# Mixture-of-experts layer after attention: ranks of the first batch one step earlier, another refill rule for the row slots, shared slices between the last expert tiles, and final sums by VectorE

**Profiler page.** The page is one execution under the profiler, slowest core; times in us unless marked ns, Lnnn a source line. Parts: engine busy times, 40 slices in busy tenths (PEclk is TensorE's granted clock), DMA queues, the critical chain, the costliest instruction groups (busy, mean ns, idle before and its releaser), DMA issues.

```text
span 295.9 us, 5574 instructions
## 1 busy us (share of the span) xinstructions
PE 262.9 (89%) x1661; PEld 234.7 (79%) x1661; DVE 163.7 (55%) x467; ACT 137.0 (46%) x352; POOL 135.0 (46%) x161
## 2 busy tenths in 40 slices
PE   0989998998999979979999849999999999799971
PEld 0968787886898966968999848888887878599961
DVE  0567477897678597546796412323232323228964
ACT  0265356764665554454232314666665656423400
POOL 8313136743423323277677601555655655607200
PEclk9999999999999999979999998999999999989987
DMA  6999700000000007983245635365555555259232
GB/s 205 394 377 334 54 1 3 1 0 2 0 0 3 0 0 236 392 317 109 93 146 179 199 111 140 111 162 169 171 154 149 160 155 160 83 187 394 89 142 71
DMA packets 28110, 41.81 MB, mean 141 GB/s; under 512 B 6993, under 2 KB 20818, under 8 KB 27826
## 3 DMA queue, kind: packets, MB, share of 16 engines
q1 hardware_dynamic: 22032, 24.23, 27.9%
q0 software_dynamic: 3792, 10.43, 9.7%
q10 hardware_dynamic: 2258, 6.82, 6.6%
HBM read 24.82 MB, written 18.77 MB: 147 GB/s over the span
## 4 chain that ended last, share of the span: by engine, by line
PE 65%; DVE 10%; SPq 7%; DMA 7%; issue 4%; ACT 4%; POOL 1%; DVEq 0%; ACTq 0%
PE quad L742 12%; PE quad L683 11%; PE result L562 9%; PE result L754 6%; PE quad L539 6%; PE result L697 4%; SPq L303 3%; PE turned L736 3%; SPq L300 3%; DMA expert_bufs<-tokens_by_expert 3%; DMA attn_w<-in_wk 2%; DMA results<-expert_bufs 2%; PE turned L553 2%; DVE probs L1078 2%; PE result L609 2%
## 5 line engine op out<-in xcount | busy, mean ns | idle before, releaser
L465 POOL DMA_INDIRECT results<-expert_bufs x47 | 45.0, 958 | 45.2 <-ACT expert_bufs L977 45.2
L742 PE MATMUL quad<-we_sb,expert_bufs 128*128 x188 | 49.7, 388 | 0.0
L401 POOL TENSOR_TENSOR probs<-probs,srec 128x616 f32<-128x616 f32 x16 | 19.5, 1216 | 60.8 <-DVE srec L1092 60.8
L1366 DVE TENSOR_TENSOR expert_bufs<-expert_bufs,quad 128x128 f32<-128x128 f32 x47 | 13.6, 289 | 57.8 <-ACT expert_bufs L970 57.8
L562 PE MATMUL result<-vo_sb,pt_sb 128*128 128x256 f32 (+1 forms) x160 | 37.9, 384 | 3.4 <-DVE x_all L1121 1.7
L683 PE MATMUL quad<-x2t_high,wsi_high 128*128 128x256 f32 x128 | 38.0, 297 | 0.6 <-ACT expert_bufs L977 0.6
L683 PE MATMUL quad<-x2t_high,wsi_low 128*128 128x256 f32 x128 | 37.5, 293 | 0.0
L434 POOL DMA_INDIRECT tokens_by_expert<-rows,pos x32 | 32.2, 1008 | 11.1 <-issue 7.9
L683 PE MATMUL quad<-low,wsi_high 128*128 128x256 f32 x128 | 37.2, 290 | 0.0
L562 PEld LDWEIGHTS result<-vo_sb,pt_sb 128*128 128x128 f32 (+1 forms) x160 | 29.4, 190 | 8.3 <-issue 2.4
L742 PEld LDWEIGHTS quad<-we_sb,expert_bufs 128*128 128x128 f32 x188 | 33.0, 196 | 2.7
(11 more groups left out here) (182 smaller groups left out, 572.8 us busy)
## 6 DMA issues: line engine op xcount, KB each, us to landing
we_sb<-in_w_expert ACTq DMA_DIRECT2D x4, 1536.0 KB, 7.9
expert_bufs<-tokens_by_expert SPq DMA_DIRECT2D x47, 130.0 KB, 2.1
tokens_by_expert<-filler SPq DMA_DIRECT2D x1, 3968.0 KB, 25.3
tokens_by_expert<-tokens_by_expert SPq DMA_DIRECT2D x16, 130.0 KB
rows<-results SPq DMA_DIRECT2D x4, 512.0 KB, 7.8
we_sb<-results SPq DMA_DIRECT2D x4, 512.0 KB, 8.4
x_all<-in_x SPq DMA_DIRECT2D x3, 512.0 KB, 10.1
out_x<-x_all SPq DMA_DIRECT2D x3, 512.0 KB, 2.7
```

The source lines that it names most:

```text
L401: pool.tensor_tensor(p3, p3, srec[:, par, :].unsqueeze(2).to_broadcast([P, H, M]), ALU.mult).then_inc(S["probs_set"], 1)
L465: pool.indirect_dma_start(results_dram, bass.IndirectOffsetOnAxis(xs[:, t % XS_RING, D:D + 1].bitcast(U32), 0), ys[:, t % YS_RING, :], Non ...
L742: last = mm(quad[:, 0, t % 2, 0:2 * P], xst[:, t % 2, k, :], we_flat[:, bass.ds(off + k * 2 * P, 2 * P)], start=(k == 0), stop=(k == KD - 1))
L1366: v.tensor_tensor(eh[:, t % 2, :], esg[:, t % 2, :], quad[:, 0, t % 2, P:2 * P], ALU.mult).then_inc(S["eh_set"], 1)
```

**Starting point.**

| what | value |
| --- | --- |
| median of 3 runs | 295.31 us (293.17 to 295.36) |
| the profiled execution's own time | 297.64 us |
| its span | 295.9 us |
| busy: TensorE, VectorE, ScalarE, GpSimd | 262.9, 163.7, 137.0, 135.0 us |
| mean granted clock of TensorE | 0.971 |
| first indirect scatter of rows starts | 125.14 us |
| the 32 scatters: busy, idle before them | 32.2 us, 11.1 us |
| first block of expert rows: load issued, landed | 173.06 us, 176.38 us |
| last expert tile's product ends | 257.74 us |
| results' first load issued | 261.06 us |
| the three sums by GpSimd (L473), each | 2.40, 2.39, 2.38 us |
| last sum ends on VectorE | 292.16 us |

**Reference program.**

```python
x = x + attention(layernorm(x), ctx)             # x: 2 x 1024 rows of 256, 77 context rows, 8 heads
h = layernorm(x)
gates = softmax(h @ Wg.T)                        # 16 experts
scores, inds = top_k(gates, 2); scores /= sum(scores)
y = sum over the 2 choices of scores * (silu(h @ We_gate.T) * (h @ We_up.T)) @ We_down.T     # hidden 128
shared = (silu(h @ Ws_gate.T) * (h @ Ws_up.T)) @ Ws_down.T                                   # hidden 512
x = x + y + sigmoid(h @ Wsg.T) * shared
```

**Change tried.** The first batch's ranks move from loop step 15 to 14 (logits at steps 6, 10 and 15 in place of 6, 10 and 14), and GpSimd sends three tiles inside step 15 and one inside step 16. ScalarE runs one small Silu at step 14. After the loop the last logits, their ranks and the counts stand earlier among the shared slices, and VectorE writes the counts' row ahead of the positions. A slot of the ring is reloaded once TensorE has transposed it and VectorE has copied its two extra fields (result row and weight) into `keep`; before, it was reloaded once the tile's result had been sent. Four slices of the sixth shared group are issued around the last two expert products, into other PSUM banks (`shared_bank`). The sums of the two choices leave GpSimd: VectorE adds both directly to `x_all`, and the last four tiles get their shared part last. The last stores are of two, one and one tile.

```diff
+    LOGITS_AT = (6, 10, T - 1)
+    TURNED_AT = (7, 11)
+    RANKS_AT = T - 2
...
+        def shared_bank(n):
+            m, last = n - NG_FIRST * SJ, (ET - 1) % 2
+            if m < 0:
+                return quad[:, n % 4 // 2, n % 2, :]
+            return (turned[:, 1 - last, :], turned[:, last, :], quad[:, 0, 1 - last, :], quad[:, 0, last, :],
+                    quad[:, 1, last, :], quad[:, 1, 1 - last, :])[m % 6]
...
                 if t >= XS_RING:
-                    sp.wait_ge(ys_sent[t % YS_RING], 16 * ((t - XS_RING) // YS_RING + 1))
+                    sp.wait_ge(S["xst_in_ps"], t - XS_RING + 1)
+                    sp.wait_ge(S["kept"], t - XS_RING + 1)
                 load(t, ahead.pop(0))
...
-            stores = [(q * G4, G4) for q in range(T // G4 - 1)] + [(T - G4, G4 // 2), (T - G4 // 2, G4 // 2)]
+            last_stores = ((T - 4, 2), (T - 2, 1), (T - 1, 1))
...
+                if t == T - 1:
+                    pool.wait_ge(S["rows_filled"], 32)
+                    stamp_first(0)
+                    scatter(0, 0, range(0, 3))
+                if t == T:
+                    scatter(0, 0, range(3, G4))
                 if 1 <= t:
                     rstd(t - 1)
...
-            for q in range(ADDED):
-                group = slice(q * G4, (q + 1) * G4)
-                pool.wait_ge(results_in[q][0], 16)
-                pool.wait_ge(results_in[q][1], 16)
-                pool.tensor_tensor(first[:, group, :], first[:, group, :], second[:, group, :],
-                                   ALU.add).then_inc(S["choices_added"], 1)
...
             pe.wait_ge(S["shifted"], T)
-            shared_in(0, (0, 1))
+            shared_in(0, (0,))
             turn_xn2(T - 2)
+            pe.wait_ge(S["pt_set"], T)
+            turn_logits(TG - 2, turned[:, 1, :])
+            shared_in(0, (1,))
+            turn_xn2(T - 1)
             shared_in(0, (2,))
-            turn_xn2(T - 1)
+            pe.wait_ge(S["x2t_low_set"], T)
+            logits(TG - 1, turned[:, 0, :])
             shared_in(0, (3,))
-            shared_in(1, (0,))
-            pe.wait_ge(S["x2t_low_set"], T)
-            pe.wait_ge(S["pt_set"], T)
-            logits(TG - 1, turned[:, 0, :])
-            shared_in(1, (1,))
+            pe.wait_ge(S["lg_set"], TG - 1)
             turn_logits(TG - 1, turned[:, 1, :])
-            shared_in(1, (2, 3))
+            shared_in(1)
             shared_out(0)
-            shared_in(2, (0, 1))
             pe.wait_ge(S["lg_set"], TG)
             count(turned[:, 1, 3 * P:3 * P + E])
...
+                if t >= ET - 2:
+                    shared_in(NG_FIRST, (t - ET + 2,))
                 expert_out(t, offs.pop(0))
 
+            shared_in(NG_FIRST, (2, 3))
             pe.wait_ge(S["ys_set"], ET)
-            shared_in(NG_FIRST)
...
+                if t == RANKS_AT:
+                    nc.scalar.activation(silu_seed[:, :], exponent[:, :], ACT.Silu)
...
+            def keep_fields(t):
+                dve.wait_ge(xs_in[t % XS_RING], (t // XS_RING + 1) * 16)
+                v.tensor_copy(keep[:, t, :].bitcast(I32), xs[:, t % XS_RING, D:D + 2].bitcast(I32)).then_inc(S["kept"], 1)
...
+            def add_choices(q):
+                group = slice(q * G4, (q + 1) * G4)
+                if q < TG - 1:
+                    dve.wait_ge(S["shared_added"], (q + 1) * G4)
+                dve.wait_ge(results_in[q][0], 16)
+                v.tensor_tensor(x_all[:, group, :], x_all[:, group, :], first[:, group, :], ALU.add).then_inc(S["first_added"], 1)
+                dve.wait_ge(results_in[q][1], 16)
+                dve.wait_ge(S["first_added"], q + 1)
+                v.tensor_tensor(x_all[:, group, :], x_all[:, group, :], second[:, group, :], ALU.add).then_inc(S["combined"], 1)
+
+            n0 = NG_FIRST * SJ
+            hs_product(n0)
+            for n in range(n0 + 1, n0 + 6):
                 shared_h(n)
...
+            add_choices(0)
+            shared_h(n0 + 6)
+            shared_h(n0 + 7)
+            add_shared(2 * NG_FIRST)
+            add_shared(2 * NG_FIRST + 1)
+            add_choices(1)
+            shared_h(n0 + 8)
+            shared_h(n0 + 9)
+            shared_h(n0 + 10)
+            add_choices(2)
+            shared_h(n0 + 11)
+            hs_rest(n0 + 11)
+            add_choices(3)
+            dve.wait_ge(S["combined"], TG)
+            for t in range(T - 4, T):
                 add_shared(t)
```

More of the change, by code:

```diff
@@ L63, in build @@
     TG = T // G4
-    ADDED = TG - 1
     R8 = 8
@@ L181, in build @@
         tile_row = sb("tile_row", [1, ET], I32)
+        keep = sb("keep", [P, ET, 2])
+        silu_seed = sb("silu_seed", [P, 1])
         pos = sb("pos", [P, 2, T], U32)
@@ L334, in _ @@
             out_rows = rows(out)
-            stores = [(q * G4, G4) for q in range(T // G4 - 1)] + [(T - G4, G4 // 2), (T - G4 // 2, G4 // 2)]
-            for n, (t, size) in enumerate(stores):
-                sp.wait_ge(S["combined"], n + 1)
+            for q in range(TG - 1):
+                sp.wait_ge(S["combined"], q + 1)
+                b, tb = q * G4 // TB, q * G4 % TB
+                sp.dma_start(out_rows[:, b, tb:tb + G4, :], x_all[:, q * G4:(q + 1) * G4, :]).then_inc(S["out_stored"], 16)
+            sp.wait_ge(S["combined"], TG)
+            last_stores = ((T - 4, 2), (T - 2, 1), (T - 1, 1))
+            for t, size in last_stores:
+                sp.wait_ge(S["shared_added"], t + size)
                 b, tb = t // TB, t % TB
                 sp.dma_start(out_rows[:, b, tb:tb + size, :], x_all[:, t:t + size, :]).then_inc(S["out_stored"], 16)
-            sp.wait_ge(S["out_stored"], 16 * len(stores))
+            sp.wait_ge(S["out_stored"], 16 * (TG - 1 + len(last_stores)))
         @block.gpsimd
@@ L430, in stamp_second, with scatter @@
                 pool.wait_ge(S["stamped"], 5 * r + 1 + 2 * (h + 1))
-            def scatter(g, c):
-                for t in range(g * G4, (g + 1) * G4):
+            def scatter(g, c, part=range(G4)):
+                for t in range(g * G4 + part[0], g * G4 + part[-1] + 1):
                     pool.indirect_dma_start(xs_dram, bass.IndirectOffsetOnAxis(pos[:, c, t:t + 1], 0),
@@ L451, in _ @@
                 step(t)
[L452 to L460, removed]
+            scatter(1, 0)
+            stamp_second(0)
+            scatter(0, 1)
+            stamp_second(1)
+            scatter(1, 1)
+            stamp_first(1)
+            scatter(2, 0)
+            scatter(3, 0)
+            stamp_second(2)
+            scatter(2, 1)
+            stamp_second(3)
+            scatter(3, 1)
             for t in range(ET):
                 pool.wait_ge(S["ys_set"], t + 1)
-                pool.indirect_dma_start(results_dram, bass.IndirectOffsetOnAxis(xs[:, t % XS_RING, D:D + 1].bitcast(U32), 0),
+                pool.indirect_dma_start(results_dram, bass.IndirectOffsetOnAxis(keep[:, t, 0:1].bitcast(U32), 0),
                                         ys[:, t % YS_RING, :], None).then_inc(ys_sent[t % YS_RING], 16)
-            for q in range(ADDED):
-                group = slice(q * G4, (q + 1) * G4)
-                pool.wait_ge(results_in[q][0], 16)
-                pool.wait_ge(results_in[q][1], 16)
-                pool.tensor_tensor(first[:, group, :], first[:, group, :], second[:, group, :],
-                                   ALU.add).then_inc(S["choices_added"], 1)
         @block.tensor
@@ L653, in step @@
                     pe.wait_ge(S["x2t_low_set"], t - 2)
[L654 to L660, removed]
+                if t == 6:
+                    pe.wait_ge(S["ws_split"], len(ws_slices))
+                if t in LOGITS_AT:
+                    logits(LOGITS_AT.index(t), result_1)
+                if t in TURNED_AT:
+                    turn_logits(TURNED_AT.index(t), result_1)
+                if t == RANKS_AT:
                     pe.wait_ge(S["consts_set"], 1)
-                    ranks(0, result_1[:, P:P + R8 * E])
+                    ranks(0, result_1[:, 0:R8 * E])
                 attend(t)
[L664 to L668, removed]
+                if t in LOGITS_AT:
+                    pe.wait_ge(S["lt_set"], LOGITS_AT.index(t) + 1)
+                if t in TURNED_AT:
+                    pe.wait_ge(S["lg_set"], TURNED_AT.index(t) + 1)
+                if t == RANKS_AT:
                     pe.wait_ge(S["ranked"], 1)
@@ L676, in shared_in @@
                     n = g * SJ + j
-                    if n >= 4:
+                    m, last_tile = n - NG_FIRST * SJ, ET - 1
+                    if 4 <= n and m < 0:
                         pe.wait_ge(S["hp_set"], n - 3)
+                    if 0 <= m < 2:
+                        pe.wait_ge(S["xst_set"], last_tile + m)
+                    if 2 <= m < 4:
+                        pe.wait_ge(S["eh_set"], last_tile + m - 2)
+                    if 4 <= m < 6:
+                        pe.wait_ge(S["eht_set"], ET)
+                    if 6 <= m:
```

(79 more changed lines are left out.)

24 lines of the change are left out of this document (9 added, 15 removed).

**Outcome.** Run time went down by 3.0%.

The changed kernel takes 286.28 us (median of 4 runs, 285.62 to 286.94) against 295.34 us for the kernel before (4 runs, 293.17 to 295.53) on the same chip. The ratio is 0.9699 with a 95% interval of 0.9644 to 0.9754, so it is faster by 9.1 us.

The account below looks back on a forecast made before the run. The prediction took three places to be set by something other than TensorE's work: hand-over 4, expert loop 1.3 and end 3 us, together 8.3 us, from 295.3 to 287.0 us, with a range of 283.5 to 291.5 us.

Parts of the forecast that it names:

- The hand-over moves by 4 us: Between shared work and experts: scatters started about five microseconds earlier, counts a few, save 4 us until TensorE's shared work bounds.
- The early scatters give back a little: Around the loop's end: three scatters ahead of a normalization of the last tiles cost a little, within the 4 us.
- The ring is worth 1.3 us: In the expert loop: earlier refills take nearly all of TensorE's other waits for blocks, counted as 1.3 us.
- The end is worth 3 us: After the last expert tiles: slices in idle stretches, sums off GpSimd and a smaller last store, 3 of roughly 6 us.
- The strongest way to slower: VectorE's sums hold TensorE's last two groups, early scatters delay normalizations: about 297 us; chance 0.03 for over 1% slower.
- VectorE would still hold the last output group: At the end: VectorE does eight sums of 1.2 us, four before the last products are released, so that group waits.

**Why the prediction was right in its total, and where its terms were off.**

The main cause of the measured gain is the hand-over to the experts. In the kernel before, TensorE was through with its shared products at about 172 us and waited, 3.0 us at once, for the first block of expert rows, whose load was issued at 173.06 us; in the changed kernel the load is issued at 168.29 us and TensorE goes on without a wait. With the hand-over alone put back the kernel took 290.28 us, 4.0 us more than the changed kernel's 286.28 us, out of 9.1 us in all (3.1 us when each is set against the kernel before on its own chip).

- "The hand-over moves by 4 us, until TensorE's own work bounds it." Right: the first expert product moved by 4.1 us. The restart at a higher clock gives 1.2 us more, since with the hand-over put back the expert products took 75.9 us instead of 74.7 us. The prediction had the kernel before held by the scatters, with the fills of the experts' last blocks beside them. There SyncE waited for no scatter: the fills alone held the first load, and the scatters would by estimate have let it go 1 to 2 us sooner. Both queues still had to move. With only the first four scatters sent after the loop again the kernel took 291.03 us and the first load was issued at 172.91 us; with only the counts' row about 3 us late the load was issued at 170.38 us. What the prediction called about five microseconds for the start of the scatters was 6.6 us.
- "The early scatters give back a little." In the traces the last attention products start at 121.03 us against 119.34 us before, but behind ScalarE's table load rather than behind the scatters: that load of 1.28 us now stands in the loop (at 118.84 us), where before it stood in front of the first shared slice's Silu (at 125.30 us). TensorE's shared work still ended at about 172 us in both, so the gain was not reduced: from 125 to 135 us TensorE was busy for 9.5 us at a granted clock of 1.00, where before it was busy for 8.1 us at 0.87 and 0.79. The Trainium skill, ScalarE: Activation LUTs, section "What ACT_TABLE_LOAD costs", gives 1283 ns for such a load, and the trace agrees with 1.28 us; moving it did not shorten it.
- "The ring is worth 1.3 us." The size came near by luck. The 1.3 us were all of TensorE's waits for blocks but the longest; 0.75 us of them are the wait for the second block, which stands ahead of the first expert product and belongs to the hand-over. In the expert loop itself the waits sum to 0.6 us, but such waits do not hold the tiles that are spread out around them. The stretch shortened by 2.9 us, of which 1.2 us are the restart and 1.7 us the ring; with the old refill rule alone put back it took 2.4 us more in its trace. By the medians that kernel took 287.10 us, 0.8 us more, and nothing more by the ratios to the kernel before, so the term's size in the medians stays open.
- "The end is worth 3 us." This is the term that was sized most wrongly: it was 4.5 us in the traces. The table divides the end, counted from the last expert input product, at the last output group of 24 products (rounded):

| traces, us | up to the last group | the group | behind it | sum |
| --- | --- | --- | --- | --- |
| kernel before | 30.2 | 4.6 | 6.3 | 41.2 |
| changed kernel | 28.6 | 5.1 | 2.9 | 36.7 |
| slices put back behind the last tile | 32.0 | 5.5 | 2.9 | 40.4 |
| sums put back on GpSimd | 27.0 | 3.1 | 6.3 | 36.4 |

In these traces the slices between the last tiles are worth 3.7 us, nearly all of the gain: without them two slices took 4.64 us at a granted clock of 0.66 instead of 2.85 us, behind pauses of about half a microsecond. By the medians that kernel took 288.39 us, 2.1 us more. Moving the sums only shifts time from behind the last group to ahead of it, and brought nothing that the traces show. That VectorE would still hold the last output group was right: TensorE waits 4.4 us for it, where before it waited 2.0 us. The prediction placed four of VectorE's eight sums of 1.2 us ahead of that group's release; all eight stand there.
- The strongest way to slower did occur in part: the sums hold back TensorE's last group, though not the last two, and its clock falls (0.59 there). It did not make the kernel slower, since only 2.9 us instead of 6.3 us stand behind the last products.

The sum of 8.3 us stands beside 9.1 us in the medians and 11.5 us in the traces. In the traces each of its terms was too small, 4 for 5.3 us with the restart, 1.3 for 1.7 us, and 3 for 4.5 us; that the total lies so near the medians owes something to the 2.4 us by which the two savings differ.

Left open: why the saving in the traces is some 2 us larger than that in the medians. The four timed executions beside the changed kernel scatter over 2.4 us, and the profiled one was slower than all of them, at the lowest granted clock that this kernel had in any run, 0.971; its executions at 0.981 and 0.982 had spans of 292.0 to 294.2 us where those at 0.971 had 295.2 to 296.0 us. Only one execution has a trace, so where that clock was lost is not known. Nor was the changed kernel run beside its variants on one chip, so the sizes of the smaller parts hold to about a microsecond at best. What the earlier table load does by itself was not run either.

**What to carry to other kernels.**

Where a consumer waits for several producers, put the end of each queue beside the end of the consumer's own work: here the later queue kept TensorE waiting for 3 us and the other one, by estimate, ended 1 to 2 us ahead of it, so moving one alone brings 2 us at most, and moving both far enough meets TensorE's own work, which is then the next limit. A sum of waits does not tell what a late transfer costs: waits of 0.7 us stood in a stretch that was 2.4 us longer. Fill the pauses of a dependent chain's last links with independent products, and count the clock behind the pause, not only the pause. Before moving sums to another engine, look at which side of the last products they will stand.

**What was not expected of the hardware.**

- The length of a pause of TensorE alone did not tell the clock behind it. In the kernel before a pause of 2.0 us was followed by 24 products in 4.64 us, at a granted clock of 0.66 between 285 and 290 us. In the run with the sums on GpSimd the pause was 2.8 us, and the same 24 products took 3.12 us at 1.00. In the changed kernel it was 4.4 us, and they took 5.12 us at 0.59. What decided it is not shown.
- In the changed kernel's trace ten attention products took 4.11 us at 110.05 us, at a granted clock of 0.66 between 110 and 115 us. The five variants with the same order in the loop on TensorE show 1.00 in that stretch, and their first expert product came no earlier for it (172.71 to 173.16 us in the three in which the hand-over was left alone, against 173.01 us).
- VectorE's subtraction of 128x256 took 2.07 to 2.32 us beside GpSimd's sums of 128x1024 (2.4 us) and 0.42 us without them, yet its span was 284.1 us against 284.4 us of the changed kernel, where no operation of VectorE was stretched so.
